# Row loads on SyncE, scatters ahead of the last routing steps, the w2 split in the last slots: a vision tower block on one core

## Chip, cores and metric

The kernel runs on one core of one Trainium2 chip. The metric is device time in microseconds of one execution (lower is better). A core has five instruction streams, each in its own order: TensorE (PE in the profile, with PEld its weight loads), VectorE (DVE), ScalarE (ACT), GpSimd (POOL) and SyncE (SP, which here only issues DMAs). They wait for each other and for DMAs by semaphores.

## The reference

What is computed, cut to what matters here:

```python
# x: (32, 256, 64, 64). One token is a 4x4 patch of pixels: 32 x 256 tokens of 256 channels.
h = tokenizer(x)                            # mean of the patch asks its 16 pixels in 8 heads, projection, + mean
h = concatenate([cls_tok, h], axis=1)       # 32 x 257 tokens
h = h + rnn(layernorm(h))                   # h_t = tanh(W_ih x_t + W_hh h_(t-1) + b), over the 32 images
t = layernorm(h).reshape(-1, 256)
probs = softmax(t @ router_w.T)             # 8 experts
rw, re = top_k(probs, 2); rw = rw / rw.sum(-1)
ffn = t                                     # every token through its two experts
for e in range(8):
    y = gelu(t @ w1[e] + b1[e]) @ w2[e] + b2[e]
    ffn = ffn + combine[:, e:e+1] * y       # combine: rw at the chosen experts, 0 elsewhere
out = h + ffn
```

## The kernel before

The work is a token stage and an expert stage, two blocks of the program; every engine ends its part of the first before any engine starts the second.

**Token stage.** A unit is 128 tokens (half an image); there are 64, and slots k = 1 to 66 run over them as a pipeline: in slot k unit k is begun (`front`), k - 1 is scored (`mid`), k - 2 is projected (`back`), k - 3 goes through the recurrence (`end`), and token tile k - 4 is normalized and its router logits are computed (`late`: `route_stats`, `route_norm` on VectorE, `route_scale`, `route_base` on GpSimd, `turn_tok`, `logits` on PE, `keep_base`, `keep_row` on SyncE, which write h + tok and tok to DRAM). Slots 65 and 66 have no `front` and no `mid`. A 65th token tile holds the 32 class tokens. Token tiles 63 and 64 are normalized in the expert stage (its steps 0 to 3).

**Routing.** The 65 token tiles are in three groups of 31, 23 and 11 (`SIZES`). When a group's logits are there, VectorE works out in eight pieces (`route_piece`, one per slot) which two slots of the group's sorted list each token gets; piece 6 ends with `slots_done`, piece 7 (`experts_of`) makes the table of experts. The pieces of group two fall in slots 58 to 65, those of group three in even steps 8 to 22 of the expert stage.

**Scatter.** GpSimd then sends each token row to its two places in DRAM (`scatter`, line 412: two indirect DMAs a token tile), from a row tile loaded back from DRAM (`load_row`, line 401). A row tile's buffer may be loaded again when the two scatters that read it have landed; `load_row` waits for that on the engine that issues it. Group one is scattered in slots 43 to 58, two tiles a slot, with SyncE loading into a ring of two buffers. Groups two and three, 34 tiles, are scattered in the expert stage; there GpSimd loads the rows itself, into a ring of four.

**Weights.** w1 and w2 are split into a high and a low half in fp16: ScalarE makes the high (`weights_high`, line 802), VectorE the low (`weights_low`, line 1222), in four parts. Parts 0 and 1 (w1) are at the end of slots 63 and 64, parts 2 and 3 (w2) both at the end of slot 66.

**Expert stage.** 86 expert tiles of 256 sorted rows (38, 30 and 18 of the three groups), one a step. In step k PE turns tile k + 4 (`turn_x`, line 1486), does the first product of tile k + 2 and the second of tile k. VectorE in step k writes y_s of tile k - 1 (line 1571), the low halves gl of tile k + 1 (1555) and of xT of tile k + 4 (1560), and then the output additions that fall due (`final`, lines 1579 and 1584, one for each token tile). SyncE in step k loads x of tile k + 7 (line 388), stores y_s of tile k - 1 (line 1372), and loads bases and stores outputs.

**Order of the last part.** `gather` (line 1421, two indirect DMAs a token tile) brings back the two expert rows of each token. GpSimd issues all scatters first, then the 65 gathers in order of token tiles; the first gather of a group waits until every y_s of the group is stored. A gather may run at most eight tiles ahead of the additions. The step at which an addition stands in VectorE's order is fixed by a list made when the program is built: token tile t is due at the latest of 0.82 steps after the tile before and 3.5 steps after its group's last expert tile. So the addition of token tile 0 stands in step 42. What isn't due by step 86 follows behind it (tiles 49 to 64).

Of the kernel before, what the change touches and what calls it, by code (L numbers as in the profile page):

```python
# [13 lines left out]
HEADS, E = 8, 8  # L14
# [4 lines left out]
UNITS = B * TOKS // P  # L19
# [12 lines left out]
T_ALL = UNITS + 1  # L32
SIZES = [31, 23, 11]
# [3 lines left out]
TILES = [(2 * P * n + E * (WIDE - 1)) // WIDE for n in SIZES]  # L37
TILES_ALL = sum(TILES)
NT, NMAX = max(TILES), max(SIZES)
RX = 2  # L40
XT, AHEAD = 8, 7
# [55 lines left out]
def group_of(t):  # L97
    return [g for g in GROUPS if FIRST[g] <= t][-1]
# [7 lines left out]
def weights_now(k):  # L106

    return {UNITS - 1: [0], UNITS: [1], UNITS + 2: [2, 3]}.get(k, [])


def scatter_now(k):

    first = FIRST[0] + SIZES[0] + 4 + 8
    return [t for t in (2 * (k - first), 2 * (k - first) + 1) if 0 <= t < SIZES[0]]


def vit_tower(nc, xc_in, xp_in, cls_tok, ln_q_w, ln_q_b, wqT, ln_kv_w, ln_kv_w_col, ln_kv_b, wk, wvT, projT, proj_b,
# [6 lines left out]
    with ctx:  # L124
# [412 lines left out]
        def _(sp):  # L537
# [32 lines left out]
            def slot(sp, u, front, mid, back, end, late):  # L570
# [16 lines left out]
                if more_xc:  # L587
                    wait(sp, s["s_ps"], v, 1, 1)
                    wait(sp, s["q_ps"], u, 1, 1)
                    load_xc(sp, v.c, v.k + XC, [0])  # L590
                if late:
                    keep_base(sp, t)
                    keep_row(sp, t)
# [15 lines left out]
                if u.k == UNITS:  # L609
                    sp.wait_ge(s["s_ps"], UNITS - 1)  # L610
                    for e in range(E):
                        sp.dma_start(w2_in_s[:, e, :, :], w2[e].rearrange("(c p) n -> p c n", p=P)).then_inc(w2_in, 16)
                if u.k == UNITS + 2:
                    sp.wait_ge(s["s_ps"], UNITS)
                    for q in range(RX):
                        sp.wait_ge(sent[q], 32 * len(range(q, SIZES[0], RX)))
                    for k in range(AHEAD):
                        load_tile(sp, 0, k, k)

# [82 lines left out]
        def _(act):  # L702
# [101 lines left out]
            def slot(act, u, front, mid, back, end, late):  # L804
                v, w, z = u.before(), u.before(2), u.before(3)
                if front:
                    mean_out(act, u)
# [19 lines left out]
                if late:  # L827
                    route_turned(act, u.k - 4, FB)
                if end:
                    hidden(act, z)  # L830
# [278 lines left out]
        def _(dve):  # L1109
# [115 lines left out]
            def slot(dve, u, front, mid, back, end, late):  # L1225
                v, w, z = u.before(), u.before(2), u.before(3)
                if front:
# [3 lines left out]
                    mean_norm(dve, u)  # L1231
                if late:
                    route_stats(dve, u.k - 4)
                if mid:
                    unmask(dve, v)
                if end:
                    token_norm(dve, z)
                if late:
                    route_norm(dve, u.k - 4)
                if front:  # L1240
                    stats(dve, u, [5])
# [16 lines left out]
                for g, part in pieces_now(u.k):  # L1258
                    route_piece(dve, g, part)
                for k in weights_now(u.k):  # L1260
# [41 lines left out]
        BEFORE = [sum(TILES[:g]) for g in GROUPS]  # L1302
        RF, RX2, YS = 8, 4, 5
        xrow2 = [sb(f"xrow2_{i}", [P, C]) for i in range(RX2)]
# [19 lines left out]
        ga_in = sent + [sem(f"e_ga{i}_in") for i in range(RF - RX)]  # L1324
        ga_before = [32 * len(range(q, SIZES[0], RX)) for q in range(RX)] + [0] * (RF - RX)
        hb_in = [sem(f"e_hb{i}_in") for i in range(RF)]
        out_done = clear + xrow_in + [w1_in, w2_in, s["consts_in"]]
        out_before = [16 * ((2 * TILES[g] + 2) // 3) for g in GROUPS]
        out_before += [16 * len(range(q, SIZES[0], RX)) for q in range(RX)] + [16 * E, 16 * E, 16 * (NCONST + 1)]

# [8 lines left out]
        for t in range(T_ALL):  # L1339
            ready.append(max(ready[-1] + 0.82, BEFORE[group_of(t)] + TILES[group_of(t)] + 3.5))  # L1340
            if ready[-1] < N:
                final_step[t] = int(ready[-1]) + 1
# [5 lines left out]
        LATE = range(len(final_step), T_ALL)  # L1348
        rest = range(SIZES[0], T_ALL)

# [7 lines left out]
        def _(sp):  # L1358
            def load_x(sp, k):
                g, j = tile_of(k)  # L1360
                if j == 0 and g > 0:
                    for q in range(RX2):
                        sp.wait_ge(sent2[q], 32 * len(range(q, FIRST[g] + SIZES[g] - SIZES[0], RX2)))
                if k >= XT:
                    sp.wait_ge(s["tt_ps"], k - XT + 1)
                load_tile(sp, g, j, k)
# [13 lines left out]
            def store_out(sp, t):  # L1380
                sp.wait_ge(s["f_done"], t + 1)
                dst = out[:, 0, :] if t == UNITS else out[t // HALVES, 1 + t % HALVES * P:1 + (t % HALVES + 1) * P, :]
                sp.dma_start(dst, fin[t % RF][0:rows_of(t), :]).then_inc(out_done[t % RF], 16)

            sp.dma_start(b2_rep[:, :, :], b2.partition_broadcast(P)).then_inc(b2_in, 16)
            for k in range(N + 1):
                if k + AHEAD < N:
                    load_x(sp, k + AHEAD)
                if 0 <= k - 1 < N:
                    store_y(sp, k - 1)  # L1390
# [19 lines left out]
        def _(pool):  # L1410
# [12 lines left out]

            for t in (UNITS - 1, UNITS):
                route_scale(pool, t)
                route_base(pool, t)
            ring = (xrow2, xrow2_in, sent2, SIZES[0])
            for t in rest[:RX2 - 1]:
                load_row(pool, t, *ring)
            for t in rest:  # L1430
                scatter(pool, t, *ring)
                if t + RX2 - 1 in rest:
                    load_row(pool, t + RX2 - 1, *ring)
            for t in range(T_ALL):
# [220 lines left out]
```

## Time and profile before

| | us |
|---|---|
| runs of the kernel before | 1459.01, 1455.0, 1459.55 (median 1459.01) |
| the profiled execution, its own time | 1458.3 |
| its span, from the first to the last instruction | 1456.3 |
| token stage, up to the first matmul of the expert stage | 1115.4 |
| expert stage, from there to y_s of the last tile | 301.9 |
| from there to the end of the span | 39.0 |

PE is busy for 90% of the span, VectorE 70%, ScalarE 56%, GpSimd 49%. How to read the rows: a timeline row gives the start and the duration in us, engine, line, operation, output and inputs, the count of merged instructions, and in brackets how long the engine was idle before it and what released it. SPq and POOL rows of DMAs are the time of their issue. Rows on windows give, for each stretch, the busy time of each engine, PE's granted clock as a share of full speed, the busy share of the DMA engines, and GB/s.

### The profile page before, as it was taken

To read this page: it belongs to the slowest core of one execution; us is meant where nothing else is said; L and a number is where in the kernel's file an instruction comes from. 1 tells how busy PE (TensorE), PEld (TensorE's weight loads), DVE (VectorE), ACT (ScalarE), POOL (GpSimd) and SP (SyncE) were. 2 spreads that over 40 slices of the span, in tenths; PEclk is the share of its full clock that TensorE was granted. 3 is DMA by queue.
4 is the path that set the end of the run, shared out by engine and by line. 5 is a ranking of instruction groups with operands and counts; after the bars stand their busy time and mean duration, and the time that the engine had idled before them with its cause. 6 is when DMAs were issued, how large, how long until landed. Compare 5 with 4: busy or idle time off the path is not lost. (4 is left out here: it accounts for less than half of the span.)

```text
span 1456.3 us, 61845 instructions
## 1 busy us (share of the span) xinstructions
PE 1317.3 (90%) x25169; PEld 1068.5 (73%) x25169; DVE 1025.0 (70%) x2724; ACT 815.3 (56%) x1999; POOL 711.2 (49%) x853
## 2 busy tenths in 40 slices
PE   5899999999999999999999999999986999899970
PEld 3677778777777777777777777777765899777850
DVE  4667776776767776787877676777864786478874
ACT  1555556555565556555555555556565767555640
POOL 2243444443343444433466666664421576776476
PEclk8999999999999999999999999999998999899995
DMA  8989899988889899888999999998543788799887
GB/s 292 406 312 309 295 299 308 305 293 284 296 300 305 297 295 299 305 287 275 295 324 333 340 345 352 333 340 308 168 133 108 246 293 284 241 311 330 275 287 226
DMA packets 186613, 423.68 MB, mean 291 GB/s; under 512 B 23968, under 2 KB 89312, under 8 KB 186208
## 3 DMA queue, kind: packets, MB, share of 16 engines
q1 hardware_dynamic: 170336, 380.27, 76.7%
q0 software_dynamic: 14048, 38.16, 8.0%
q8 instruction: 204, 3.34, 0.9%
q10 hardware_dynamic: 1952, 1.32, 0.3%
q14 instruction: 73, 0.60, 0.1%
HBM read 332.26 MB, written 87.39 MB: 288 GB/s over the span
## 5 line engine op out<-in xcount | busy, mean ns | idle before, releaser
L1124 DVE BATCH_NORM_STATS2 st<-xp 128x6 f32<-128x512 f32 x512 | 340.0, 695 | 15.1 <-DMA xp<-xpix 14.6
L652 POOL TENSOR_TENSOR rs_px<-px_ve,half_neg 128x16 f32<-128x16 f32 x64 | 186.9, 2921 | 158.8 <-DVE px_ve L1129 158.8
L766 ACT ACTIVATE zT<-bank 128x512 f32<-128x512 f32 x256 | 138.5, 597 | 83.2 <-PE bank L969 83.2
L759 ACT ACTIVATE z_s<-bank 128x512 f32<-128x512 f32 x256 | 138.7, 598 | 64.7 <-PE bank L959 64.7
L928 PE MATMUL bank<-xc,u 128*32 128x64 f32 x8192 | 147.7, 220 | 20.7 <-issue 20.0
L928 PEld LDWEIGHTS bank<-xc,u 128*32 128x32 f32 x8192 | 130.4, 110 | 46.6 <-issue 35.4
L740 ACT ACTIVATE u<-bank 128x512 f32<-128x512 f32 x256 | 132.1, 603 | 50.5 <-PE bank L907 50.5
L1421 POOL DMA_INDIRECT y<-ys_dram,slot x130 | 128.7, 990 | 61.5 <-issue 37.2
L637 POOL TENSOR_TENSOR q_rs<-q_ve,half_neg 128x1 f32<-128x1 f32 x64 | 35.1, 548 | 245.2 <-DVE q_ve L1141 245.2
L969 PE MATMUL bank<-ident,z_s 128*128 128x128 f32 x1024 | 150.0, 280 | 0.9 <-ACT z_s L759 0.9
L412 POOL DMA_INDIRECT xs_dram<-xrow,slot x130 | 129.8, 998 | 38.2 <-issue 35.1
L879 PE MATMUL bank<-xp,spread 128*32 128x256 f32 x2048 | 126.4, 388 | 13.5 <-DMA xp<-xpix 12.2
L959 PE MATMUL bank<-xp,pd 64*32 64x256 f32 x4096 | 126.7, 382 | 3.2 <-ACT u L740 3.2
L1458 ACT ACTIVATE g<-bank,b_s 128x256 f32<-128x256 f32 x172 | 81.8, 476 | 79.4 <-PE bank L1508 56.0
L1193 DVE TENSOR_TENSOR h_s<-bank,rc 128x256 f32<-128x256 f32 x64 | 27.1, 424 | 138.7 <-PE bank L988 138.7
L969 PEld LDWEIGHTS bank<-ident,z_s 128*128 128x128 f32 x1024 | 111.6, 141 | 13.7 <-ACT z_s L759 1.4
L1521 PE MATMUL bank<-xp,gh 128*128 x344 | 94.5, 275 | 17.5 <-DVE gl L1555 17.5
L879 PEld LDWEIGHTS bank<-xp,spread 128*32 128x32 f32 x2048 | 61.6, 111 | 55.3 <-issue 16.5
L1571 DVE SCALAR_TENSOR_TENSOR y_s<-bank,b_rep 128x512 f32<-128x512 f32 x86 | 59.4, 690 | 60.4 <-PE bank L1523 44.9
L1136 DVE BATCH_NORM_STATS2 qst<-rT 128x6 f32<-128x256 f32 x64 | 27.2, 426 | 97.7 <-ACT rT L721 97.7
L1506 PE MATMUL bank<-xT,xp 128*128 128x256 f16 x344 | 94.7, 275 | 0.5 <-ACT gh L1458 0.5
L1523 PE MATMUL bank<-xp,gl 128*128 x344 | 94.7, 275 | 0.0
(179 smaller groups left out, 3113.6 us busy)
## 6 DMA issues: line engine op xcount, KB each, us to landing
xp<-xpix SPq DMA_DIRECT2D x256, 512.0 KB, 4.8
xc<-xg SPq DMA_DIRECT2D x256, 512.0 KB
xc<-xs_dram SPq DMA_DIRECT2D x86, 256.0 KB, 5.0
ys_dram<-y_s SPq DMA_DIRECT2D x86, 256.0 KB, 4.0
xs_dram<-zero SPq DMA_DIRECT2D x57, 384.0 KB, 5.4
base_dram<-h SPq DMA_DIRECT2D x65, 128.0 KB, 5.8
rows_dram<-tok SPq DMA_DIRECT2D x65, 128.0 KB, 5.3
hb<-base_dram SPq DMA_DIRECT2D x65, 128.0 KB, 4.5
```

The costliest lines, as they stand in the source:

```text
L412: pool.indirect_dma_start(xs_dram[g], bass.IndirectOffsetOnAxis(ap=slot_u[k][0:n, t:t + 1], axis=0), xrow[i][0:n, :], None).then_inc(sent[ ...
L652: pool.tensor_tensor(rs_px[:, :], px_ve[:, :], half_neg[:, :], ALU.pow).then_inc(s["px_done"], 1)
L740: act.activation(uv[:, k, :, :, :], BIG[k][:, :].rearrange("p (m a t) -> p m a t", m=CC, t=TS), ACT.Copy).then_inc(s["u_done"], 1)
L759: act.activation(z_s[:, r, 2 * half:2 * half + 2, :].rearrange("p a c -> p (a c)"), BIG[2 * r + half][:, :], ACT.Copy).then_inc(s["z_done" ...
L766: act.activation(zT[:, c, :, :].rearrange("p h (a r t) -> p r h a t", r=2, t=TS)[:, r, :, :, :], BIG[f][:, :].rearrange("p (a h t) -> p h ...
L879: last = mm(FB[32 * k:32 * k + 32, 0:C], spread[:, 24 - 8 * q:56 - 8 * q], xp[u.x][:, 4 * k + q, :], start=(q == 0), stop=(q == 3))
L928: last = mm(SB[32 * k:32 * k + 32, (2 * n + r) * SUB:(2 * n + r + 1) * SUB], u_s[u.two][:, c, g, :, :].rearrange("p h t -> p (h t)"), xc[u ...
L959: last = mm(BIG[2 * r + half][32 * k:32 * k + 32, n * C:(n + 1) * C], pd[64 * r:64 * r + 64, g, :, :].rearrange("p h t -> p (h t)"), xp[v. ...
L969: last = pe.transpose(BIG[f][:, n * P:(n + 1) * P], z_s[:, r, n, c * P:(c + 1) * P], ident[:, :])
L1124: dve.bn_stats(st[:, j, :], xp[u.x][:, 2 * j:2 * j + 2, :].rearrange("p i c -> p c i")).then_inc(s["st_done"], 1)
L1421: pool.indirect_dma_start(y[q][0:n, :], None, ys_dram[g], bass.IndirectOffsetOnAxis(ap=slot_u[k][0:n, t:t + 1], axis=0)).then_inc(ga_in[q] ...
L1506: mm(o, wh, xh, start=(c == 0), stop=False)
```

## The change

- SyncE loads the rows of the expert stage, 30 tiles, into a ring of eight buffers: six at once, then two a step in steps 0 to 5, then one a step (the last three from step 26 on). They stand between a step's load of x and its store of y_s.
- GpSimd scatters two tiles before it serves token tile 63, and one after each of its four operations for token tiles 63 and 64.
- Four token tiles of group two (31 to 34) are scattered in slots 65 and 66, two a slot, with the ring of two buffers and SyncE's loads.
- Part 2 of the weight split goes into slot 65 (ScalarE behind `route_turned`, VectorE behind `route_norm`), part 3 into slot 66 (ScalarE first, VectorE behind `experts_of` of group two, which moves there from slot 65). In slot 66 `route_stats` goes behind `token_norm`.
- SyncE issues the first seven x loads ahead of `keep_base` and `keep_row` in slot 66.
- The additions are due 0.86 steps after each other and 4.0 steps after their group: the first ones, of token tiles 0 and 1, stand in step 43, and 48 instead of 49 stand in steps up to 86.

```diff
+SENT = SIZES[0] + 4
 def weights_now(k):
-    return {UNITS - 1: [0], UNITS: [1], UNITS + 2: [2, 3]}.get(k, [])
+    return {UNITS - 1: [0], UNITS: [1]}.get(k, [])
 def scatter_now(k):
+    if k > UNITS:
+        t = SIZES[0] + 2 * (k - UNITS - 1)
+        return [t, t + 1] if t + 1 < SENT else []
...
@@ SyncE, token stage: slot
+                if u.k == UNITS + 2:
+                    sp.wait_ge(s["s_ps"], UNITS)
+                    for q in range(RX):
+                        sp.wait_ge(sent[q], 32 * len(range(q, SIZES[0], RX)))
+                    for k in range(AHEAD):
+                        load_tile(sp, 0, k, k)
                 if late:
                     keep_base(sp, t)
                     keep_row(sp, t)
...
@@ ScalarE, token stage: slot
+                if u.k == UNITS + 2:
+                    weights_high(act, 3)
...
                 if late:
                     route_turned(act, u.k - 4, FB)
+                if u.k == UNITS + 1:
+                    weights_high(act, 2)
                 if end:
                     hidden(act, z)
@@ VectorE, token stage: slot
-                if late:
+                last = u.k == UNITS + 2
+                if late and not last:
                     route_stats(dve, u.k - 4)
                 if end:
                     token_norm(dve, z)
+                if late and last:
+                    route_stats(dve, u.k - 4)
                 if late:
                     route_norm(dve, u.k - 4)
+                if u.k == UNITS + 1:
+                    weights_low(dve, 2)
+                if last:
+                    experts_of(dve, 1)
+                    weights_low(dve, 3)
...
@@ expert stage
-        RF, RX2, YS = 8, 4, 5
+        RF, RX2, YS = 8, 8, 5
-            ready.append(max(ready[-1] + 0.82, BEFORE[group_of(t)] + TILES[group_of(t)] + 3.5))
+            ready.append(max(ready[-1] + 0.86, BEFORE[group_of(t)] + TILES[group_of(t)] + 4.0))
-        rest = range(SIZES[0], T_ALL)
+        rest = range(SENT, T_ALL)
+        ring = (xrow2, xrow2_in, sent2, SENT)
+        def rows_at(k):
+            n, held_up = 6 + 2 * min(k, 6) + max(k - 6, 0), rest.index(FIRST[-1]) + RX2
+            if n >= held_up:
+                return rest[held_up + k - 26:][:1] if k >= 26 else []
+            return rest[n:n + (2 if k < 6 else 1)]
...
@@ SyncE, expert stage
+            for t in rest[:6]:
+                load_row(sp, t, *ring)
             sp.dma_start(b2_rep[:, :, :], b2.partition_broadcast(P)).then_inc(b2_in, 16)
             for k in range(N + 1):
                 if k + AHEAD < N:
                     load_x(sp, k + AHEAD)
+                for t in rows_at(k):
+                    load_row(sp, t, *ring)
                 if 0 <= k - 1 < N:
                     store_y(sp, k - 1)
...
@@ GpSimd, expert stage
-            for t in (UNITS - 1, UNITS):
+            scatter(pool, rest[0], *ring)
+            scatter(pool, rest[1], *ring)
+            for n, t in enumerate((UNITS - 1, UNITS)):
                 route_scale(pool, t)
+                scatter(pool, rest[2 + 2 * n], *ring)
                 route_base(pool, t)
-            ring = (xrow2, xrow2_in, sent2, SIZES[0])
-            for t in rest[:RX2 - 1]:
-                load_row(pool, t, *ring)
-            for t in rest:
+                scatter(pool, rest[3 + 2 * n], *ring)
+            for t in rest[6:]:
                 scatter(pool, t, *ring)
-                if t + RX2 - 1 in rest:
-                    load_row(pool, t + RX2 - 1, *ring)
```

## Rows read from the trace of the kernel before

**Rows 1.** VectorE's timeline in the expert stage: y_s of tiles 40, 41, 42, 44, 67

```profile
1251.22 0.69 DVE L1571 SCALAR_TENSOR_TENSOR y_s<-bank,b_rep 128x512 f32<-128x512 f32 x1 [1.17 <-PE bank L1523]
1254.28 0.69 DVE L1571 SCALAR_TENSOR_TENSOR y_s<-bank,b_rep 128x512 f32<-128x512 f32 x1 [1.17 <-PE bank L1523]
...
1266.31 0.48 DVE L1579 SCALAR_TENSOR_TENSOR mid<-y,gate,hb 128x256 f32<-128x256 f32 x1 [10.14 <-DMA y<-ys_dram,slot]
...
1267.66 0.69 DVE L1571 SCALAR_TENSOR_TENSOR y_s<-bank,b_rep 128x512 f32<-128x512 f32 x1 [0.35 <-issue]
...
1276.91 0.69 DVE L1571 SCALAR_TENSOR_TENSOR y_s<-bank,b_rep 128x512 f32<-128x512 f32 x1 [0.34 <-issue]
...
1359.75 0.69 DVE L1571 SCALAR_TENSOR_TENSOR y_s<-bank,b_rep 128x512 f32<-128x512 f32 x1 [0.46 <-PE bank L1523]
```

**Rows 2.** GpSimd's timeline in the expert stage: row loads (L401), scatters (L412), gathers (L1421)

```profile
1151.35 0.58 POOL L401 DMA_DIRECT2D xrow<-rows_dram  x1
...
1153.52 0.96 POOL L412 DMA_INDIRECT xs_dram<-xrow,slot  x1 [0.30 <-issue]
1155.51 0.58 POOL L401 DMA_DIRECT2D xrow<-rows_dram  x1 [1.03 <-DMA xs_dram<-xrow,slot]
...
1231.04 0.58 POOL L401 DMA_DIRECT2D xrow<-rows_dram  x1 [2.80 <-DMA xs_dram<-xrow,slot]
...
1261.08 0.86 POOL L412 DMA_INDIRECT xs_dram<-xrow,slot  x1 [0.30 <-issue]
1262.25 1.00 POOL L1421 DMA_INDIRECT y<-ys_dram,slot  x1 [0.30 <-issue]
...
1364.49 0.95 POOL L1421 DMA_INDIRECT y<-ys_dram,slot  x1 [22.21 <-DMA ys_dram<-y_s]
...
1451.26 0.87 POOL L1421 DMA_INDIRECT y<-ys_dram,slot  x1 [0.30 <-issue]
```

**Rows 3.** PE's timeline: the first matmul behind the stall

```profile
1269.08 0.37 PE L1521 MATMUL bank<-xp,gh 128*128 x1 [7.09 <-DVE gl L1555]
```

**Rows 4.** Windows behind PE's two waits: third from last is the granted clock

```profile
1115.00:1120.00 5.00, 3.95 (x18) 3.21 (x19) 1.64 (x3) 1.79 (x3) 0.00 (x0) 0.50 0.75 279
...
1269.00:1274.00 5.00, 4.92 (x24) 3.75 (x25) 4.22 (x8) 2.16 (x5) 3.78 (x5) 0.50 0.85 268
```

**Rows 5.** Timelines around the seam of the two stages: VectorE, SyncE, PE

```profile
1099.05 0.42 DVE L1193 TENSOR_TENSOR h_s<-bank,rc 128x256 f32<-128x256 f32 x1 [3.71 <-PE bank L988]
...
1103.60 0.41 DVE L313 TENSOR_SCALAR tok<-h,emv,ers 128x256 f32<-128x256 f32 x1 [0.44 <-POOL ers L325]
...
1110.02 4.90 DVE L1222 SCALAR_TENSOR_TENSOR xp<-xc,xp 128x512 f16<-128x512 f32 x8 [0.65 <-ACT xp L802]
...
1105.76 3.25 SPq L388 DMA_DIRECT2D xc<-xs_dram  x7
...
1115.40 1.94 PE L1486 MATMUL bank<-ident,xc 128*128 128x128 f32 x8 [6.14 <-PEq L1297]
```

**Rows 6.** DMA issues of 1105 to 1115, 1150 to 1160, 1220 to 1240: last, us to landing

```profile
rows_dram<-tok SPq DMA_DIRECT2D x1, 128.0 KB, 1.8
xc<-xs_dram SPq DMA_DIRECT2D x7, 256.0 KB, 2.8
...
xc<-xs_dram SPq DMA_DIRECT2D x3, 256.0 KB, 4.7
xrow<-rows_dram POOLq DMA_DIRECT2D x3, 128.0 KB, 4.8
...
xc<-xs_dram SPq DMA_DIRECT2D x7, 256.0 KB, 6.4
```

**Rows 7.** GpSimd's timeline: the addition of token tile 63 (`route_base`)

```profile
1131.46 0.73 POOL L330 TENSOR_TENSOR h<-h,tok 128x256 f32<-128x256 f32 x1 [2.55 <-DVE tok L313]
```

**Rows 8.** PE's timeline: expert tile 13 is turned

```profile
1152.68 0.60 PE L1486 MATMUL bank<-ident,xc 128*128 128x128 f32 x4
```

**Rows 9.** SyncE's own waits in the expert stage: us in total, times, longest

```profile
SPq L1363 <- DMA xs_dram<-xrow,slot: 4.8, 1, 4.8
```

More of the change, by code:

```diff
@@ L612, in slot @@
                         sp.dma_start(w2_in_s[:, e, :, :], w2[e].rearrange("(c p) n -> p c n", p=P)).then_inc(w2_in, 16)
[L613 to L618, printed above, removed]
             over_slots(sp, slot)
@@ L1258, in slot @@
                 for g, part in pieces_now(u.k):
-                    route_piece(dve, g, part)
+                    if part < 7 or u.k < UNITS + 1:
+                        route_piece(dve, g, part)
                 for k in weights_now(u.k):
@@ L1324, in vit_tower @@
         ga_in = sent + [sem(f"e_ga{i}_in") for i in range(RF - RX)]
-        ga_before = [32 * len(range(q, SIZES[0], RX)) for q in range(RX)] + [0] * (RF - RX)
+        ga_before = [32 * len(range(q, SENT, RX)) for q in range(RX)] + [0] * (RF - RX)
         hb_in = [sem(f"e_hb{i}_in") for i in range(RF)]
@@ L1328, in vit_tower @@
         out_before = [16 * ((2 * TILES[g] + 2) // 3) for g in GROUPS]
-        out_before += [16 * len(range(q, SIZES[0], RX)) for q in range(RX)] + [16 * E, 16 * E, 16 * (NCONST + 1)]
+        out_before += [16 * len(range(q, SENT, RX)) for q in range(RX)] + [16 * E, 16 * E, 16 * (NCONST + 1)]
         def tile_of(k):
@@ L1362, in load_x @@
                     for q in range(RX2):
-                        sp.wait_ge(sent2[q], 32 * len(range(q, FIRST[g] + SIZES[g] - SIZES[0], RX2)))
+                        sp.wait_ge(sent2[q], 32 * len(range(q, FIRST[g] + SIZES[g] - SENT, RX2)))
+                    for q in range(RX):
+                        sp.wait_ge(sent[q], 32 * len(range(q, SENT, RX)))
                 if k >= XT:
```

## The prediction, made before the change was run

> **What bounds the kernel now.** The views were read in this order: busy time by stretch, the start times of VectorE's writes of y_s (one for each expert tile), the waits ahead of VectorE and PE, then GpSimd's own order. Up to about 1058 us the token stage keeps PE full and the change doesn't touch it; all that it moves lies behind that. Three places count.
>
> First, the expert stage. A step (one tile) takes 3.06 us while only tiles run. Then y_s of tile 42 comes 13.4 us after that of tile 41, because the first output addition stands in VectorE's order and waits 10.1 us for its gather [rows 1]. The gather can't be issued: GpSimd is still scattering the token tiles of groups two and three, its last scatter starts at 1261.08 and its first gather at 1262.25 [rows 2]. The data were ready: y_s of the last tile of group one (tile 37) is written four steps before tile 41's, at about 1242. So this is one engine's order, no lack of data. PE waits 7.1 us in it [rows 3], and the granted clock then reads 0.50, the lower level of 1.2 GHz [rows 4].
>
> Second, the tail. GpSimd waits for the last tile of group two (tile 67) and then issues 68 gathers back to back, 1364.49 to 1451.26, one every 1.28 us; with the last one's landing, addition and store this ends the run [rows 2]. The end is thus y_s of tile 67 (1359.75) plus 96.6 us, as long as GpSimd stays the slowest there. The change alters nothing in this piece but which additions lie in it, so **what it is worth is what it moves tile 67**.
>
> Third, the seam between the stages. VectorE's last work of the token stage is the second half of the w2 split, ending at 1114.9, and every engine starts again behind it, PE at 1115.40 with 6.1 us idle ahead [rows 5].
>
> **Part one: scatters ahead of time.** GpSimd loses its 34 row loads (0.58 us and a gap of 0.3 each in its order) and four tiles' scatters (2.54 us a tile: two issues of about 0.97 and two gaps of 0.3 [rows 2]), and it starts as soon as the first rows land behind the seam, no more behind the additions of tokens 63 and 64. From the tenth tile on it runs at 2.54 us a tile, has done group two by about 1175, waits for the third routing near 1190 to 1200 and ends near 1220 to 1230. Its first gather then waits only for tile 37, at 1247 plus whatever the stage is late, and lands well ahead of the first addition, which also goes one step later. From tile 41 to 67 the kernel before took 105.5 us [rows 1]. Without the stall it is one step of 3.06 and 25 steps with 30 additions. The steps that already carry additions give the price: tile 44 to 67, 23 steps in 82.8 us, 3.60 each at 1.17 additions a step [rows 1]; at 1.20 a step this makes 90.0 plus 0.7 for the denser ones. 105.5 - 93.8 = **11.7 us gained**. The cover is wide: GpSimd may be 25 us late before the wait comes back. The 31st addition now falls behind tile 67, where four steps are without any, so I cost it at nothing; without that room it would be 0.5.
>
> **Part two: the last two slots.** The w2 split leaves the end of slot 66 (4.9 us of VectorE [rows 5]). Its first half goes behind route_norm in VectorE's slot 65: ScalarE start to VectorE end is about 3.2, so it ends near 1100.0 and holds token_stats, which began at 1099.05 [rows 5], by 0.9; the five expert-table operations (1.4 us) that leave this slot pay for it. The second half fits while VectorE waits for the recurrence. But GpSimd gets two tiles' scatters per slot: the second of slot 65 follows token_scale (about 1101.9) and runs to 1104.8, so route_scale of token tile 62, which ran at 1102.9, waits for it; tok of tile 62 comes at 1105.5 instead of 1103.60 [rows 5], and PE's recurrence, queued behind turning it, 1.9 later. VectorE would be done at 1111.2. SyncE and GpSimd now hold each other: the load of row tile 34 waits until tile 32's scatter has landed, because the ring has two buffers; the seven x loads are queued behind it, and GpSimd's scatter of tile 34, which needs that row, comes last. I take 2.1 for a landing in this quiet stretch (a row's write took 1.8 there [rows 6]): 1104.8 + 2.1, row at 1109.0, GpSimd done at 1112.2. **The seam comes 2.7 earlier**, not the 4.9 of the split. Upper bound with landings of 5.9 and 4.8 as under load [rows 2, 6]: 3.7 later. The x loads start about 1107.3 (before 1105.76 [rows 5]) and land by the seam. PE's idle ahead of it shrinks from 6.1 to about 1; before, the stretch behind it ran at 0.50 [rows 4]. Between 0 and 2 us can come back there; I take 0.8, since ScalarE and VectorE turns lie between those matmuls.
>
> **Part three: SyncE loads the rows.** This one costs. In each of the steps 0 to 5 two rows are loaded ahead of the store of y_s, from 6 on one, in a ring of eight, and each waits on SyncE until the tile eight places back has landed. Queued behind that wait are the store of y_s and, one step on, the load of x seven tiles ahead. GpSimd can't feed this ring at the start: it must first serve tokens 63 and 64. Its token addition of 63 starts at 1131.46 [rows 7]; the fourth tile follows and ends 1134.7; then route_scale of 64 (0.55), the fifth tile (2.5), the addition of 64 (0.7; its input is there by then) and the sixth tile: 1141.1. Four more tiles at 2.54: the tenth is issued at 1151.3. When does it land? GpSimd's own row loads show it: they wait for the pair of scatters that ended 3.1 us earlier, and 21 of 30 (the one at 1151.35 is one) wait for nothing; 1155.51 waited 1.0, the longest 2.8 [rows 2]. So mostly under 3.1, at times 4.1, at most 5.9; I take 2.9, and from below 1.8 [rows 6]. SyncE in step 5 then issues that row, the store, and the two writes of token 64 (0.46 each, by 3.25 for seven [rows 5]), 1.8 in all, before step 6 can load x of tile 13, which lands 4.7 later (2.8 to 6.4 elsewhere; row of this stretch [rows 6]). 1151.3 + 2.9 + 1.8 + 4.7 = 1160.7. PE turned tile 13 at 1152.68 [rows 8]. **Lost: 8.0 us**, between 5.0 (1.8 and 2.8) and 12.7 (5.9 and 6.4). Tiles 11, 12 and 14 come out at 4 to 7, so the thirteenth decides; from there GpSimd's 2.54 a tile is shorter than a step and the lag shrinks. What is lost in PE's order here isn't won back later, since a step is PE's own time. All times in this part ride on the seam together.
>
> A like wait stands in the kernel before: SyncE held the x load of tile 38 for 4.8 us behind a scatter, with nothing issued meanwhile [rows 9]; there seven tiles were in hand and PE felt none of it.
>
> **Sum.** -11.7 - 2.7 - 0.8 + 8.0 = -7.2. The profiled execution took 1458.3 (span 1456.3), so 1451.1; it lies 0.7 under the median of 1459.0, so **1451.8**. The lower bounds of all terms together (2.0 for the clock, 5.0 for the ring) give 1447.6, the upper ones 1463.7, which is rival 2 below; the forecast's own range, 1447.5 to 1457, reaches to the lower end and half way to the upper.
>
> **Rivals.** (1) SyncE's waits are hidden, 1443.8 (8.0 less). For it: x loads were issued some 10 us ahead of use, and landings may be quicker in the emptier first steps. Against it: of those 10, the landing takes 4.7, and the wait is longer than the rest. The Trainium skill (DMA: Bandwidth & Descriptors, Issuing engines are not separate DMA queues) says that the choice of issuing engine only changes sequencer time, usually small; by that rule this is the outcome. (2) Slower: scatters land late and hold SyncE in both places. At 5.9 the seam is 3.7 later and part three costs 12.7: -11.7 + 3.7 + 12.7 = +4.7, 1463.7. It turns slower once seam and ring together lose over 11.7. For it: the longest wait [rows 2]; against: only one such wait in 30, and landings at the seam are short [rows 6]. (3) The change doesn't do what it says: GpSimd isn't free by step 43 and the stall stays; then earlier losses hide in it and the time is 1456 to 1459. It needs 25 us of lateness that no row shows. (4) PE's waits in part three lower its clock. After the 7.1 us wait it read 0.50 for the next 5 us [rows 4], which costs up to 2.5: 1454.3. For it: the longest piece, at tile 11, is near 4 us; against: the next load bounds the next tile anyway, so slower matmuls fall into a later wait, and in the sum I add nothing. The Trainium skill (TensorE: Matmul & The Clock Gate, Part 1) holds that the gated clock is the default state and that only activity lifts it; by that rule this rival is what happens.
>
> **How the numbers follow.** Forecast 0.53 with its own range 1447.5 to 1457; rival 1 0.20, rival 2 0.12, rival 3 0.05, rival 4 0.10. The range 1443 to 1461 leaves out part of 1 and most of 2. 0.3% is 4.4 us, about what a measurement can tell from no change. Faster (below 1454.6): 0.38 of the forecast, all of rival 1, half of rival 4, 0.63. Slower: half of rival 2 and a little for an unseen wait, 0.09. Same: the rest, 0.28.
>
> **What the changed profile would show.** Right: y_s of tile 42 one plain step behind 41, no wait of 10 us on a gather; the first gather near 1250, released by a store of y_s; PE waiting for x loads between tiles 10 and 14, 8 us in all, SyncE waiting for scatters in the same stretch; the first matmul of the expert stage near 1112.5; tile 67 near 1352 and 96 to 97 us from there to the end. Wrong: no PE wait on x before tile 15 (rival 1), a seam at or behind 1115 (rival 2), a granted clock of 0.50 between tiles 11 and 16 (rival 4), GpSimd waiting for additions behind tile 67 (the tail isn't its own any more).

## The result: slower by 5 to 7 us, and where the profile shows it

The changed kernel takes 1464.85 us in the median of 10 runs, the kernel before 1457.77 us in 10 runs beside them: a ratio of 1.0048 (95% interval 1.0033 to 1.0064), 7 us slower. A second series, 12 runs against 17, gave 1.0032 (1.0009 to 1.0055), 4.7 us slower. The forecast of 7.2 us faster has the wrong sign. The profiled execution of the changed kernel took 1461.33 us, its span is 1459.5.

The lines of the changed kernel that answer to [rows 1], [rows 2], [rows 5] and [rows 8] are these. First VectorE's timeline: y_s of tiles 0, 24, 41, 42, 44 and 67.

```profile
1136.99 0.69 DVE L1601 SCALAR_TENSOR_TENSOR y_s<-bank,b_rep 128x512 f32<-128x512 f32 x1 [0.89 <-issue]
...
1219.43 0.69 DVE L1601 SCALAR_TENSOR_TENSOR y_s<-bank,b_rep 128x512 f32<-128x512 f32 x1 [1.17 <-PE bank L1553]
...
1271.39 0.69 DVE L1601 SCALAR_TENSOR_TENSOR y_s<-bank,b_rep 128x512 f32<-128x512 f32 x1 [1.17 <-PE bank L1553]
1274.45 0.69 DVE L1601 SCALAR_TENSOR_TENSOR y_s<-bank,b_rep 128x512 f32<-128x512 f32 x1 [1.12 <-PE bank L1553]
...
1281.90 0.69 DVE L1601 SCALAR_TENSOR_TENSOR y_s<-bank,b_rep 128x512 f32<-128x512 f32 x1 [0.53 <-issue]
...
1362.39 0.69 DVE L1601 SCALAR_TENSOR_TENSOR y_s<-bank,b_rep 128x512 f32<-128x512 f32 x1 [0.34 <-issue]
```

The stall is gone: tile 42 comes 3.06 behind tile 41, where [rows 1] have 13.38 with a wait of 10.14 on a gather. From tile 41 to 67 it took 91.0 instead of 105.5. But tile 24 comes 82.4 behind tile 0 (73.1 in the kernel before), and tile 0 itself 7.8 later. GpSimd's timeline, the end of the token stage, the third group's first scatter, and the first gather:

```profile
1108.90 0.72 POOL L334 TENSOR_TENSOR h<-h,tok 128x256 f32<-128x256 f32 x1 [0.53 <-DVE tok L317]
1109.79 1.04 POOL L416 DMA_INDIRECT xs_dram<-xrow,slot  x1 [0.17 <-issue]
1111.13 1.32 POOL L416 DMA_INDIRECT xs_dram<-xrow,slot  x1 [0.30 <-issue]
1112.76 1.50 POOL L416 DMA_INDIRECT xs_dram<-xrow,slot  x1 [0.30 <-issue]
1114.56 0.96 POOL L416 DMA_INDIRECT xs_dram<-xrow,slot  x1 [0.30 <-issue]
...
1208.01 0.96 POOL L416 DMA_INDIRECT xs_dram<-xrow,slot  x1 [24.57 <-DVE slot L517]
...
1262.74 1.01 POOL L1452 DMA_INDIRECT y<-ys_dram,slot  x1 [25.99 <-DMA ys_dram<-y_s]
```

GpSimd now has 26 us to spare before its first gather, which waits for the store of tile 37 alone. The issue of its last scatter of the token stage ends at 1115.52. PE, in its own timeline, begins the expert stage 7.4 us after that, and then waits three times for x, at tiles 11, 12 and 13:

```profile
1122.87 1.51 PE L1516 MATMUL bank<-ident,xc 128*128 128x128 f32 x6 [8.39 <-PEq L1314]
...
1157.42 0.70 PE L1516 MATMUL bank<-ident,xc 128*128 128x128 f32 x4 [2.76 <-DMA xc<-xs_dram]
1162.94 0.66 PE L1516 MATMUL bank<-ident,xc 128*128 128x128 f32 x4 [0.58 <-DMA xc<-xs_dram]
1169.19 0.66 PE L1516 MATMUL bank<-ident,xc 128*128 128x128 f32 x4 [2.97 <-DMA xc<-xs_dram]
```

Tile 13 is turned 46.3 us after the first matmul; before, by [rows 5] and [rows 8], 37.3. That is the 9 us of the ring. Two windows, first matmul to tile 13, before and then changed, say what they are made of:

```profile
1115.40:1152.68 37.28, 36.10 (x306) 31.91 (x307) 22.38 (x44) 25.80 (x61) 12.42 (x17) 0.93 0.59 201
1122.87:1169.19 46.32, 39.31 (x306) 33.43 (x307) 24.04 (x46) 28.01 (x64) 29.98 (x31) 0.88 0.70 227
```

PE is idle for 5.8 us more, and the same 306 matmuls are busy for 3.2 us more, at a mean granted clock of 0.88 instead of 0.93. SyncE's timeline, with the same reading as [rows 9], shows what x was queued behind:

```profile
1159.47 4.35 SPq L405 DMA_DIRECT2D xrow<-rows_dram  x2
1163.88 0.42 SPq L1399 DMA_DIRECT2D ys_dram<-y_s  x1
1164.35 0.45 SPq L383 DMA_DIRECT2D rows_dram<-tok  x1
1164.84 0.45 SPq L378 DMA_DIRECT2D base_dram<-h  x1
1165.34 0.46 SPq L392 DMA_DIRECT2D xc<-xs_dram  x1
```

The two rows of step 5 hold SyncE for 4.35 us until the tenth scatter has landed; the store, the two writes of token 64 and then x of tile 13 come behind it, in the order that part three of the prediction gives.

What lies between 1115.5 and 1122.9? The timeline has no row there. A view by source line does: it lists what the block's closing line put on each engine (minimum, median and maximum in ns, then the first and last start). Of the kernel before:

```profile
L1297 POOLq DRAIN  x1: 5927/5927/5927, 1104.1 to 1104.1; - x1
L1297 DVEq DRAIN  x1: 1305/1305/1305, 1113.7 to 1113.7; - x1
```

and of the changed kernel:

```profile
L1314 POOLq DRAIN  x1: 10192/10192/10192, 1112.2 to 1112.2; - x1
L1314 DVEq DRAIN  x1: 464/464/464, 1114.2 to 1114.2; - x1
```

Every engine ends its part of a block with a DRAIN and only then lets the barrier go. GpSimd's began in its queue at 1104.1 before and was over at 1110.0, 5.2 us behind the end of its last instruction (1104.82). VectorE's split ended only at 1114.9, so nothing waited for it. In the changed kernel it ends at 1122.4, 6.9 us behind the last scatter's issue, and everything waits for it. The Trainium skill (VectorE: DVE Perf Modes, The DRAIN you can't avoid) describes the DRAINs that frame a kernel as some 12 ns on all engines. At the start of this kernel four engines' DRAINs take 7 to 10 ns and GpSimd's 169 ns; those at this block's end, inside the kernel, took 0.1 to 10.2 us, so they aren't of that kind.

### The profile page after: what moved, and what is told of

The parts are those of the page before. It is cut to its first block and busy times, and to the rows that moved or that the text cites. A ratio compares the mean times of both kernels' runs of the same rounds, so it can differ in the third digit from the quotient of the medians.

```text
span 1459.5 us, 61851 instructions
## 1 busy us (share of the span) xinstructions
PE 1317.4 (90%) x25169; PEld 1071.3 (73%) x25169; DVE 1026.1 (70%) x2724; ACT 816.7 (56%) x1999; POOL 695.1 (48%) x819
## 5 line engine op out<-in xcount | busy, mean ns | idle before, releaser
L1132 DVE BATCH_NORM_STATS2 st<-xp 128x6 f32<-128x512 f32 x512 | 339.9, 696 | 14.4 <-DMA xp<-xpix 13.9
L977 PEld LDWEIGHTS bank<-ident,z_s 128*128 128x128 f32 x1024 | 111.6, 141 | 14.1 <-ACT z_s L763 1.4
L1536 PE MATMUL bank<-xT,xp 128*128 128x256 f16 x344 | 95.2, 277 | 0.2
L1537 PE MATMUL bank<-xT,xp 128*128 128x256 f16 x344 | 95.1, 276 | 0.0
```

The lines of the kernel that those rows point to most:

```text
L977: last = pe.transpose(BIG[f][:, n * P:(n + 1) * P], z_s[:, r, n, c * P:(c + 1) * P], ident[:, :])
L1132: dve.bn_stats(st[:, j, :], xp[u.x][:, 2 * j:2 * j + 2, :].rearrange("p i c -> p c i")).then_inc(s["st_done"], 1)
L1536: mm(o, wh, xh, start=(c == 0), stop=False)
```

## Experiments

All times between stages are read from profiles in one way: the start of ScalarE's copy of tokT in slot 64, the first matmul of the expert stage, y_s of tiles 0, 24, 41 and 67, and the end of the span. What the expectations call tokT of tile 61 is the 61st of these copies, so token tile 60 counted from zero.

| kernel | tokT at | to first matmul | to y_s 0 | to 24 | to 41 | to 67 | to the end |
|---|---|---|---|---|---|---|---|
| before | 1083.9 | 31.5 | 13.8 | 73.1 | 52.0 | 105.5 | 96.6 |
| before_2 | 1093.5 | 31.3 | 14.1 | 73.4 | 52.0 | 100.7 | 96.2 |
| before_3 | 1097.7 | 34.8 | 14.1 | 73.5 | 52.0 | 101.2 | 96.3 |
| changed | 1086.0 | 36.9 | 14.1 | 82.4 | 52.0 | 91.0 | 97.1 |
| after_2 | 1089.7 | 38.3 | 14.1 | 83.4 | 52.0 | 91.3 | 97.1 |
| after_3 | 1095.4 | 35.6 | 14.1 | 84.8 | 52.0 | 92.8 | 95.8 |
| a_nosent | 1099.9 | 26.4 | 14.1 | 83.8 | 52.0 | 91.5 | 97.6 |
| b_laterows | 1094.1 | 36.2 | 14.1 | 73.9 | 52.0 | 89.6 | 96.6 |
| c_both | 1100.0 | 27.8 | 14.1 | 73.3 | 51.9 | 90.2 | 96.8 |
| c_again | 1089.3 | 28.7 | 13.5 | 73.2 | 52.0 | 92.7 | 96.6 |
| d_split | 1093.3 | 26.4 | 14.0 | 73.1 | 53.3 | 102.2 | 96.4 |
| e_slot65 | 1097.0 | 29.3 | 14.0 | 73.6 | 52.0 | 91.0 | 96.0 |
| f_lateop | 1095.0 | 31.0 | 13.9 | 73.7 | 52.0 | 91.2 | 95.7 |
| g_oldsched | 1101.5 | 28.3 | 14.0 | 73.5 | 52.0 | 92.0 | 97.1 |

### The seam: without the early scatters

```diff
-SENT = SIZES[0] + 4
+SENT = SIZES[0]
```

> The changed kernel without the four tiles scattered in slots 65 and 66; they join the scatters of the expert stage. Theory 1: what made the seam late is GpSimd's closing drain, which in the changed kernel ended 6.9 us behind the issue of its last scatter and let the barrier go only then. Without these scatters GpSimd's last work is the addition of token tile 62 (ends 1104.8 in the kernel before); its drain then ended 5.2 later at 1110.0, and VectorE without the split ends at 1109.4, so the first matmul of the expert stage comes near 1110.4, 5.0 earlier than before. Ring cost (+9.2) and gain from the stall (-14.5) stay as in the changed kernel: kernel before minus 10.3, about 1447.5. Theory 2: the seam is late because the moved halves of the split and SyncE's new order hold the token chain, scatters or not: the first matmul stays at 1118 or later and the time within 3 us of the kernel before.

Measured: ratio to the kernel before 0.9951 (0.9936 to 0.9967), 7.2 us faster. The first matmul comes 26.4 behind tokT, 5.1 earlier than before, as theory 1 has it; theory 2 falls. The 10.3 us of theory 1 are missed (the interval ends at 9.4): its gain from the stall, 14.5, came from the first profile of the kernel before, whose stall was long (see the last experiment). GpSimd's last instruction and PE's first, from the two timelines of this kernel:

```profile
1119.99 0.73 POOL L334 TENSOR_TENSOR h<-h,tok 128x256 f32<-128x256 f32 x1 [0.53 <-DVE tok L317]
...
1126.30 1.94 PE L1516 MATMUL bank<-ident,xc 128*128 128x128 f32 x8 [1.28 <-PEq L1314]
```

Its DRAIN, again by the closing line, beside VectorE's:

```profile
L1314 POOLq DRAIN  x1: 5918/5918/5918, 1120.0 to 1120.0; - x1
L1314 DVEq DRAIN  x1: 464/464/464, 1124.7 to 1124.7; - x1
```

It ends at 1125.87, VectorE's 0.7 earlier: GpSimd is still what the block waits for, now 5.15 behind an addition. The ring cost stays (83.8).

### The ring: the same loads, later

```diff
-            n, held_up = 6 + 2 * min(k, 6) + max(k - 6, 0), rest.index(FIRST[-1]) + RX2
-            if n >= held_up:
+            held_up = rest.index(FIRST[-1]) + RX2
+            if k < 6:
+                return [rest[n] for n in {0: (6, 7), 1: (8,), 2: (9,), 4: (10,)}.get(k, ())]
+            if k + 5 >= held_up:
                 return rest[held_up + k - 26:][:1] if k >= 26 else []
-            return rest[n:n + (2 if k < 6 else 1)]
+            return rest[k + 5:k + 6]
```

> The changed kernel, with the row loads of the expert stage given out later: rows 8, 9 and 10 in steps 1, 2 and 4, then row k+5 in step k from step 6 on, so that the tile eight places back has landed before SyncE comes to the load. Same loads, same ring of eight, only later. Theory 1: the 9.2 us lost between expert tiles 0 and 24 are SyncE's waits on scatters in front of the x loads. They go: tile 24 comes 73 us behind tile 0 (as in the kernel before, 73.1) and not 82.4; 9.2 us less than the changed kernel, about 1455.5 by medians (kernel before minus 2). Theory 2: the row loads themselves, on SyncE and on the DMA engines beside x loads and stores, make the x loads late: the loss stays over 6 us and the time near the changed kernel's, 1462 to 1465.

Measured: ratio 0.9966 (0.9942 to 0.9989), 5.0 us faster than the kernel before. Tiles 0 to 24 take 73.9: theory 1. The waits in the 60 us behind the seam, SyncE's and then PE's (total, times, longest), say it directly:

```profile
SPq L1401 <- DVE y_s L1603: 23.3, 11, 3.9
SPq L405 <- DMA xs_dram<-xrow,slot: 5.4, 1, 5.4
SPq L392 <- PE bank L1518: 0.5, 1, 0.5
...
PE bank L1518 <- PEq L1314: 9.1, 1, 9.1
PE bank L1518 <- DVE xT L1592: 0.6, 1, 0.6
```

In the changed kernel the same view has, from 1122 to 1180, ten waits of SyncE on scatters, 24.0 us, and three of PE on x, 6.3 us:

```profile
SPq L405 <- DMA xs_dram<-xrow,slot: 24.0, 10, 4.2
...
PE bank L1516 <- DMA xc<-xs_dram: 6.3, 3, 3.0
```

The loads on SyncE, nearly all of the thirty in this stretch, cost at most 0.8 us (73.9 against 73.1). One of them still waits for a scatter, for 5.4 us in step 1, and PE doesn't wait for x at all. So far the rule that the prediction weighed (the Trainium skill, DMA: Bandwidth & Descriptors, Issuing engines are not separate DMA queues) holds; what it doesn't speak of is the wait in front of such a load, and where ten such waits stood in front of x, that was nearly the whole price.

### Both

The two diffs above together.

> The changed kernel with both: no scatters in slots 65 and 66, and rows later. Theory 1 for seam and ring: seam 5.0 earlier, stall gone (-14.5), no ring cost: kernel before minus 19.5, 1438 to 1440. If only the seam follows theory 1: near 1448. If only the ring does: near 1452 to 1455. If GpSimd, which now has four tiles more to scatter in the expert stage, becomes late for its first gather, y_s of tile 42 shows a wait again and the time is 1443 to 1450.

> The kernel of c_both once more, beside g_oldsched and in more rounds. Stages read from its first profile (seam 3.7 earlier than in the kernel before, stall 15.3 shorter, 0.7 lost elsewhere) make 18 us less than the kernel before; its first ratio gave 10.6 to 10.9 us per thousand, 15.5 us. If the stages tell all: a ratio of 0.987 to 0.988. If something in the token stage differs between the two kernels: 0.990 or more.

Measured: 0.9894 (0.9863 to 0.9924) and 0.9889 (0.9848 to 0.9931), some 16 us less than the kernel before and a version that beats both. Tile 42 follows tile 41 by 3.05 in either profile, so the four tiles more in the expert stage don't make GpSimd late. The expected 18 to 19.5 lies inside both intervals, though above both medians; c_again's 0.9889 lies between its two theories and decides neither; the two stage sums give 16.6 and 14.0 less than the mean of the three profiles of the kernel before.

### The split alone

The moved parts of the w2 split, `route_stats` and the expert table on the kernel before; no other line.

```diff
-    return {UNITS - 1: [0], UNITS: [1], UNITS + 2: [2, 3]}.get(k, [])
+    return {UNITS - 1: [0], UNITS: [1]}.get(k, [])
...
+                if u.k == UNITS + 1:
+                    weights_low(dve, 2)
+                if last:
+                    experts_of(dve, 1)
+                    weights_low(dve, 3)
```

> The kernel before with one part of the change: the last two quarters of the w2 split go into slots 65 and 66 (with the moved route_stats and expert table), nothing else. Theory 1: the split's 4.9 us leave the end of slot 66 and the seam comes 5.0 earlier (VectorE then ends at 1109.4, GpSimd's drain at 1110.0); GpSimd's scatters, the stall and the tail all ride on it: kernel before minus 5.0, about 1453. Theory 2: the moved halves hold VectorE's token work by as much as they save, or are overtaken by another wait: minus 0 to 2.

Measured: 0.9974 (0.9951 to 0.9997), 3.8 us faster, with the first matmul 5.1 earlier. Theory 1; the stall stands as before, as the wait of the first addition in VectorE's timeline shows:

```profile
1270.80 0.48 DVE L1592 SCALAR_TENSOR_TENSOR mid<-y,gate,hb 128x256 f32<-128x256 f32 x1 [8.84 <-DMA y<-ys_dram,slot]
```

### What the drain asks for

Two kernels, one with scatters in slot 65 alone, one with a tiny instruction in place of scatters. The first is b_laterows with

```diff
-SENT = SIZES[0] + 4
+SENT = SIZES[0] + 2
```

> As b_laterows, but only two tiles are scattered ahead, both in slot 65; slot 66 has none. Read from the profile, from ScalarE's copy of tokT of tile 61 to the first matmul of the expert stage (kernel before 31.5, changed kernel 36.9, without early scatters 26.4). Theory 1: GpSimd's drain ends 5.15 us behind its last instruction, and 2.9 behind the last landing of a scatter if that is later. The chain is held by the second scatter of slot 65 as in the changed kernel, so the addition of tile 62 ends 23.6 behind tokT of tile 61; with 5.15 and 0.45 more the first matmul comes at 29.2. Theory 2: any scatter in these slots makes the drain take 7 us or more behind the last instruction: 31 or more. Theory 3: the chain is not held by the scatters, only the drain is: 26.4 to 27.

and the second c_both with

```diff
             over_slots(pool, slot)
+            pool.wait_ge(s["h2_done"], UNITS)
+            pool.memset(ones[:, :], 1.0)
```

> As c_both (no early scatters), plus one small memset on GpSimd at the end of its token-stage program, which waits for VectorE's last token_out. No DMA is added. Theory 1: the drain takes 5.15 us behind whatever GpSimd does last, a small instruction as much as a scatter: the memset starts near 25.6 behind tokT of tile 61, and the first matmul comes at 31 to 32 (c_both 27.8). Theory 2: only scatters in flight make the drain long, and the 5.2 of the kernel before were something else that ended at that time: the first matmul stays within 1.5 us of c_both's.

Measured: 29.3 and 31.0, theory 1 both times. The memset, in GpSimd's timeline, and the first matmul behind it in PE's:

```profile
1120.31 0.10 POOL L705 MEMSET ones<- 128x8 f32 x1 [4.52 <-DVE h L1225]
...
1125.99 1.94 PE L1520 MATMUL bank<-ident,xc 128*128 128x128 f32 x8 [5.85 <-PEq L1316]
```

Behind an instruction of 0.10 us the block stays open for 5 us more, with VectorE's part long closed:

```profile
L1316 DVEq DRAIN  x1: 464/464/464, 1119.8 to 1119.8; - x1
L1316 POOLq DRAIN  x1: 5260/5260/5260, 1120.3 to 1120.3; - x1
```

Over all profiles GpSimd's DRAIN ends 5.1 to 5.2 us behind its last instruction where no scatter is near, 5.5 where the last scatter is three instructions back, and 6.9, 7.0, 7.4 and 7.6 where a scatter is the last one. At the end of the run, behind the last gather, it ends 2.6 behind (first profiles of both kernels), so the 5.1 stands for this block's end alone. What it does in that time isn't shown.

### The schedule of the additions

```diff
-            ready.append(max(ready[-1] + 0.86, BEFORE[group_of(t)] + TILES[group_of(t)] + 4.0))
+            ready.append(max(ready[-1] + 0.82, BEFORE[group_of(t)] + TILES[group_of(t)] + 3.5))
```

> As c_both, with the schedule of the output additions as in the kernel before (0.82 a tile and 3.5 steps behind the group instead of 0.86 and 4.0): the first addition in step 42, 31 additions up to tile 67 instead of 30. Theory 1: the later schedule is not what took the stall away, the early scatters are; the first gather starts about 9 us ahead of tile 41 and lands in time: tile 67 within 1 us of c_both's, the time 0 to 1 more. Theory 2: without the later schedule VectorE meets gathers that haven't landed (one every 1.28 us against up to two additions a step): waits of 2 us and more in steps 42 to 50, tile 67 and the end 3 or more later.

Measured: 0.9929 (0.9900 to 0.9958), beside c_again's 0.9889 (0.9848 to 0.9931). Tile 67 comes 92.0 behind tile 41 (c_both 90.2, c_again 92.7) and no addition waits for a gather, so theory 2 falls: with SyncE loading the rows GpSimd is done in time, whatever the schedule, and that took the stall away. Theory 1's 1 us for tile 67 isn't met beside c_both (1.8 later), but c_both and c_again, one kernel, differ by 2.5 themselves. The two intervals overlap, so what the schedule itself is worth (3 us by the medians) stays open.

### The kernels before and after, again

> The changed kernel once more, for the spread of its stages between executions. By its first profile the stages behind tokT of tile 61 add up to 1.0 us more than in the kernel before (seam 5.4, start 0.3, ring 9.3, stall -14.5, tail 0.5), while the medians differ by 7.1. Theory 1: the first 1086 us, which both kernels share, vary by more than this from execution to execution, and seam and ring vary by 1 to 3 more: in new profiles the stages add up to 1 to 5, the ratio stays between 1.001 and 1.006. Theory 2: the changed kernel loses something before slot 65 in every execution: tokT of tile 61 comes 4 us or more later than in the kernel before in all profiles of one call.

> The kernel before once more, beside after_2 and after_3. Theory 1: from tokT of tile 61 to the first matmul of the expert stage 31 to 33, tiles 0 to 24 within 0.6 of 73.1, tiles 41 to 67 within 1.5 of 105.5, the tail within 1 of 96.6; the time of tokT of tile 61 is anywhere from 1080 to 1102. Theory 2: it is below 1090, as in the first profile.

> The changed kernel a third time, as after_2: seam 35 to 38, tiles 0 to 24 82 to 84, tiles 41 to 67 91 to 93, tail 96 to 97.6; by theory 1 tokT of tile 61 anywhere from 1080 to 1102.

before_3 was expected as before_2. Measured: the two kernels' times of tokT overlap (1083.9, 1093.5, 1097.7 before; 1086.0, 1089.7, 1095.4 after), so theory 2 of after_2 falls. Behind tokT the stages add up to 372.4, 367.7 and 371.8 before, to 373.5, 376.2 and 375.0 after: means of 370.6 and 374.9, 4.2 apart, which agrees with the second ratio (4.7) and is a little under the first (7.1, at least 4.8).

Four numbers lie outside what was expected. After_3 has 84.8 from tile 0 to 24 (82 to 84 expected) and 95.8 for the tail (96 to 97.6). Before_3 has 34.8 from tokT to the first matmul (31 to 33): here the granted clock differs, as the 24 us behind tokT show (third from last), of the first profile of the kernel before and then of before_3:

```profile
1083.90:1107.90 24.00, 16.35 (x188) 13.79 (x187) 12.13 (x41) 10.06 (x25) 4.17 (x7) 0.93 0.39 126
1097.70:1121.70 24.00, 16.74 (x175) 13.74 (x174) 12.12 (x41) 9.81 (x24) 4.17 (x7) 0.78 0.32 103
```

Over the same 24 us it is 0.93 in before_2, and 0.86, 0.78 and 0.91 in the three profiles of the changed kernel, so part of the spread at the seam is the clock. At an equal clock the order stays: at 0.78 before_3 has 34.8, after_2 38.3 and c_again 28.7; at 0.86 the changed kernel has 36.9, c_both and g_oldsched 27.8 and 28.3.

The fourth is the stretch from tile 41 to 67, not 105.5 but 100.7 and 101.2. The first profile of the kernel before had a long stall. GpSimd's waits between seam and first gather tell why, first before_2:

```profile
POOL xrow L401 <- DMA xs_dram<-xrow,slot: 9.9, 12, 2.3
```

and the profile of the kernel before on which the prediction rests:

```profile
POOL xrow L401 <- DMA xs_dram<-xrow,slot: 13.5, 9, 2.8
```

Its row loads waited 3.6 us longer for landings than in before_2 (in before_3 7.8 in all), its first gather went out 146.9 behind the first matmul, in the others 143.8.

## Why the prediction was wrong, point by point

**The step that failed is the seam in part two**: "VectorE would be done at 1111.2 ... GpSimd done at 1112.2. The seam comes 2.7 earlier". Split, recurrence and landings were priced near what came: the x loads, queued behind the load of row 34, start 23.7 behind tokT (forecast 1107.3, so 23.4), GpSimd's last scatter ends 29.5 behind tokT (forecast 28.3), and the split alone is worth the 5. The error is the sentence between: that the seam is where the last engine's last instruction ends. GpSimd's DRAIN stands behind it, 6.9 us here. It was in the trace of before, 5.9 us long and over by the time VectorE's split began (1110.02); the view by the barrier's line would have shown it. By the means of three profiles each the seam is 4.4 later (36.9 against 32.5) where 2.7 earlier was forecast: 7.1 us, and the upper bound of 3.7 later, made from landings, didn't hold it. (At the equal clock of 0.78 it is 3.5 later.) The four early tiles cost some 9 us (36.7 in the mean of the four profiles that have them, 27.8 in the four that differ by leaving them out, a_nosent, c_both, c_again and g_oldsched) and bought nothing: GpSimd waits 26.0 us ahead of its first gather with them and 25.9 to 26.0 in those four without, and with them it only waits longer for the third group's routing (24.6 us, in a_nosent 14.7).

**Part one** was right in mechanism, and mis-sized by the execution it was read from. Forecast 11.7; the two first profiles give 14.5; the means give 10.7 (102.4 against 91.7). The steps with additions were a little cheaper than 3.60 (25 steps in 87.9: 3.52), and the stall of the kernel before varies between 9.7 and 13.4 for the step. **Rival 3** falls with it: tile 42 comes one plain step behind tile 41.

**Part three** was right in mechanism, place and nearly in size: the tenth scatter, the queue behind it, tile 13. Forecast 8.0; measured 9.3, 10.3 and 11.6 against the first profile (means 83.5 and 73.4), inside the bounds of 5.0 to 12.7. In the first profile the tenth scatter's issue ended 37.3 behind the first matmul (35.9 forecast), the scatter took 3.3 to land (2.9 taken) and x 3.9 (4.7 taken). Rival 1 is refuted by the three waits of PE on x.

**The clock.** The 0.8 us for a shorter wait ahead of the seam are not there: PE's wait grew from 6.14 to 8.39 us, and tile 0 comes 14.1 behind the first matmul, in two profiles of the kernel before as well. In a_nosent, where PE's last wait was 1.28 us only and tile 0 takes the same 14.1, the granted clock (third from last) was near the full level up to the first matmul, over 2 us in which PE was busy for 0.73, and at the lower level behind it:

```profile
1124.30:1126.30 2.00, 0.73 (x6) 0.66 (x7) 0.42 (x1) 0.18 (x1) 0.00 (x0) 0.97 0.00 0
1126.30:1128.30 2.00, 1.94 (x8) 1.54 (x8) 0.24 (x1) 0.62 (x2) 0.00 (x0) 0.50 0.48 140
```

Rival 4 half came: with PE waiting for x the clock fell, but for part of each of these windows. The 306 matmuls to tile 13 were busy for 3.2 us more, yet the time of tile 13 follows from the tenth scatter and the queue behind it (37.3 + 3.3 + 1.8 + 3.9 = 46.3), so the slower matmuls fell into PE's waits, as the prediction argued. That is why these came to 6.3 us instead of the 8 forecast.

```profile
1155.00:1160.00 5.00, 2.58 (x14) 1.96 (x15) 1.85 (x3) 0.66 (x2) 3.78 (x5) 0.79 0.80 261
1160.00:1165.00 5.00, 4.42 (x35) 3.46 (x33) 2.02 (x4) 2.17 (x5) 3.78 (x5) 0.87 0.71 214
```

**The tail** was right: 97.1, 97.1 and 95.8 from tile 67 to the end, where 96.6 was said (the 68 gathers of the prediction have 67 steps between them, 1.30 each and not 1.28, which the 96.6 doesn't use). **Rival 2** has the sign, and by its rule (slower once seam and ring together lose over 11.7) the outcome follows: 4.4 and 10.2 make 14.6. Its mechanism, late landings at the seam, is not what happened there: the drain is. So it is luck that its 1463.7 lies so near the 1464.85 measured.

In sum: -11.7 - 2.7 - 0.8 + 8.0 was forecast; the means give -10.7 + 4.4 + 0.1 + 10.2, and 0.3 in the tail, which is +4.2 before rounding. Of the 11.4 between the two sums the seam has 7.1, the ring 2.2, the stall and the clock 0.9 to 1.0 each, the tail 0.3.

## What to carry to other kernels

Where a block ends in a barrier, read what each engine's closing instruction costs, not only where its last row ends: here, work put last on the engine with the long drain was paid with the drain, however small it was. A load that must wait for a buffer belongs where the wait is over, or behind what others need from the same queue; the loads themselves cost at most 0.8 us here, their place in the order 10. And an early start is worth only as much as its user is late: GpSimd's four early tiles only lengthened a wait that it had anyway.

## What the runs showed of the hardware that was not expected

- GpSimd's DRAIN: 5.1 to 7.6 us behind its last instruction at the end of the token stage, against 0.05 for VectorE's (0.46 long in its queue), whose last instruction was an addition of 0.42 us.
- The token stage, whose instructions up to slot 64 are the same in all these kernels, took 1083.9 to 1101.5 us to tokT of slot 64. The part of PE's idle time ahead of one line for which the profile names no cause goes with it: 20.0 us in the first profile of the kernel before, 25.5 in before_2, 29.2 in before_3. Its cause was not looked for; one profile of each kernel can't be compared by its end, only from stage to stage.
- In slot 65 the granted clock fell in some executions and not in others of the same token stage. Windows of c_again, 19 us before the first matmul:

```profile
1099.30:1101.30 2.00, 1.36 (x18) 0.98 (x22) 0.97 (x4) 0.86 (x2) 1.15 (x2) 0.51 0.00 0
1101.30:1103.30 2.00, 2.00 (x28) 1.57 (x21) 0.00 (x0) 0.53 (x2) 0.25 (x1) 0.50 0.37 125
```

and of a_nosent, as far behind tokT (10 us):

```profile
1109.90:1111.90 2.00, 1.38 (x35) 1.02 (x35) 0.94 (x4) 0.84 (x2) 1.17 (x2) 1.00 0.00 0
1111.90:1113.90 2.00, 2.00 (x22) 2.00 (x19) 0.59 (x1) 1.87 (x5) 0.22 (x1) 1.00 0.38 128
```

The stretch to the first matmul took 28.7 us in the one and 26.4 in the other.
